# A graph layer with residual layer norm: the second layer's bias added by ScalarE between PSUM and SBUF

**Profile.** The page is one execution under the profiler, slowest core; times in us unless marked ns, Lnnn a source line. Parts: engine busy times, 40 slices in busy tenths (PEclk is TensorE's granted clock), DMA queues, the critical chain, the costliest instruction groups (busy, mean ns, idle before and its releaser), DMA issues.

```text
span 568.6 us, 16493 instructions
## 1 busy us (share of the span) xinstructions
PE 494.2 (87%) x5514; PEld 285.1 (50%) x5514; DVE 514.6 (90%) x1933; ACT 306.2 (54%) x644; POOL 331.6 (58%) x314
## 2 busy tenths in 40 slices
PE   2933757609999999999999999999999999999992
PEld 2933656505555455455555554555555545545550
DVE  7999999843999999999999999999999999999982
ACT  0100000003576676676676766766767767667665
POOL 2000000077777777777877777777778777787300
PEclk9999997758999999999999999999999999999997
DMA  4990000033466656656555656566565555555510
GB/s 100 243 259 13 1 2 2 1 62 60 93 131 151 144 122 157 140 129 150 131 133 139 141 135 139 126 148 142 125 151 124 138 136 142 135 140 124 143 70 37
DMA packets 75700, 66.20 MB, mean 116 GB/s; under 512 B 50600, under 2 KB 51624, under 8 KB 75144
## 3 DMA queue, kind: packets, MB, share of 16 engines
q1 hardware_dynamic: 59200, 43.12, 31.3%
q0 software_dynamic: 9408, 9.80, 11.5%
q10 hardware_dynamic: 7056, 12.85, 6.0%
HBM read 52.78 MB, written 12.95 MB: 116 GB/s over the span
## 4 chain that ended last, share of the span: by engine, by line
PE 76%; DVE 20%; issue 1%; DMA 1%; ACT 1%; POOL 0%; SPq 0%; POOLq 0%; DVEq 0%
PE ps_hid L918 30%; PE ps_hid L912 17%; PE ps_y L931 16%; PE ps_agg L901 13%; DVE room_b L598 10%; DVE room_a L525 2%; DVE room_b L576 1%; DVE upto L571 1%; DVE mates L561 1%; PE ps_y L875 1%; DVE mates L558 1%; DVE mates L556 1%; DVE rank_upto L586 1%; DMA rows_t<-rows_tiled_dram,slot_row 1%; DVE picked L582 0%
## 5 line engine op out<-in xcount | busy, mean ns | idle before, releaser
L461 POOL DMA_INDIRECT rows_t<-rows_tiled_dram,slot_row x294 | 327.5, 1114 | 199.5 <-DVE slot_row L614 109.6
L918 PE MATMUL ps_hid<-agg,w 64*128 64x512 f32 x784 | 176.4, 589 | 0.0
L770 ACT ACTIVATE room_c<-ps_hid,b 128x1024 f32<-128x1024 f32 x98 | 109.1, 1114 | 113.8 <-PE ps_hid L918 113.3
L789 ACT ACTIVATE y_t<-res,shift,rstd 128x64 f32<-128x64 f32 x392 | 135.3, 434 | 0.9 <-DVE shift L688 0.9
L918 PEld LDWEIGHTS ps_hid<-agg,w 64*128 64x128 f32 x784 | 75.9, 187 | 92.3 <-issue 92.3
L645 DVE TENSOR_SCALAR mates<-node_order,local 128x176 bf16<-128x176 bf16 x588 | 113.2, 293 | 0.0
L912 PE MATMUL ps_hid<-x_T,w 64*128 64x512 f32 x392 | 98.4, 621 | 0.0
L931 PE MATMUL ps_y<-room_c,w 128*32 128x256 f32 x1568 | 95.0, 382 | 0.2 <-ACT room_c L770 0.2
L901 PE MATMUL ps_agg<-mates,rows_t 128*64 128x168 bf16 (+1 forms) x588 | 70.1, 246 | 13.4 <-DVE mates L648 13.3
L901 PE MATMUL ps_agg<-mates 128*64 128x168 bf16 (+1 forms) x1176 | 72.9, 242 | 0.0
L931 PEld LDWEIGHTS ps_y<-room_c,w 128*32 128x32 f32 x1568 | 45.9, 109 | 32.8 <-issue 0.8
(11 more groups left out here) (107 smaller groups left out, 342.2 us busy)
## 6 DMA issues: line engine op xcount, KB each, us to landing
x_T<-x_cols_dram SPq DMA_DIRECT2D x49, 256.0 KB, 2.8
x_t<-x_dram SPq DMA_DIRECT2D x49, 256.0 KB
out_dram<-y_t ACTq DMA_DIRECT2D x49, 256.0 KB
rows_t<-rows_dram SPq DMA_DIRECT2D x294, 32.5 KB
room_b<-macro_flat SPq DMA_DIRECT2D x4, 1200.5 KB
rows_t<-rows_tiled_dram,slot_row POOLq DMA_INDIRECT x294
mates<-bin_flat SPq DMA_DIRECT2D x4, 392.0 KB, 6.0
w<-w_dram SPq DMA_DIRECT2D x2, 192.0 KB, 26.0
```

The source lines that it names most:

```text
L461: nc.gpsimd.indirect_dma_start(out=rows_t[m % 3][:, 0, t, :], out_offset=None, in_=rows_tiled[:, :], in_offset=bass.IndirectOffsetOnAxis(a ...
L770: nc.scalar.activation(hid[:, c, :], ps_hid[c][:].rearrange("p a n -> p (a n)"), ACT.Relu, bias=b_1[:, c:c + 1]).then_inc(relu_done, 1)
L789: last = nc.scalar.activation(y_t[b][:, n, :], res[b][:, n, :], ACT.Identity, bias=shift[b][:, n:n + 1], scale=rstd[b][:, n:n + 1])
L918: mm = nc.tensor.matmul(ps_hid[c][:, a, :], w_1[feats, part, c * P:(c + 1) * P], agg[feats, part, :], start=False, stop=part == 1, skip_gr ...
```

**Old kernel.**

| what | value |
|---|---|
| time, median of 3 (lowest to highest) | 569.89 us (569.45 to 570.08) |
| the profiled execution: time, span | 570.36 us, 568.6 us |
| busy over the span: PE, DVE, ACT, POOL | 87%, 90%, 54%, 58% |
| busy from 250 to 550 us: PE, DVE, ACT | 300.0, 284.1, 212.3 us |
| granted TensorE clock from 250 to 550 us, share of full speed | 1.00 |
| shares of the chain that ended last: PE, DVE | 76%, 20% |
| one `turn` (L661), one `add_bias` (L654), mean | 0.70 us, 0.69 us |
| one `stds` (L781), mean | 0.29 us |

**Computes.**

```python
in_agg = segment_sum(edge_feat, receivers)          # (N, 64)
out_agg = segment_sum(edge_feat, senders)           # (N, 64)
upd_in = concatenate([in_agg, out_agg, x], axis=1)  # (N, 192)
hcat = relu(upd_in @ W1 + b1)                       # W1 (192, 256)
y = hcat @ W2 + b2                                  # W2 (256, 64)
out = layernorm(x + y, axis=-1)                     # no scale, no shift
```

**Patch.** DVE no longer adds the bias to x (`add_bias` is gone, and `norm` waits for x's load itself). A new function on ACT, `bias`, reads layer 2's output in PSUM in two halves of 256 columns, adds the bias of each partition's feature, and writes it to a new SBUF tile; DVE's `turn` reads that tile. `bias` of m stands on ACT ahead of `relu` of m+1, thus behind `finish` and the store of m-1. PE's layer 2 waits for `bias` of m-2 where it waited for `turn` of m-2. The tile is single: `bias` of m waits for `turn` of m-1. The bias is loaded by four more small DMAs into a column layout, and every wait for the weights counts them.

```diff
@@ loads
             with nc.allow_non_contiguous_dma(reason="256 values"):
                 sp.dma_start(b_1[:], b1.rearrange("(c p) -> p c", p=P)).then_inc(weights_in, 16)
+                for q in range(4):
+                    sp.dma_start(b_2_cols[q * SLICE:(q + 1) * SLICE], b2.rearrange("(f j) -> j f", j=SLICE)).then_inc(weights_in, 16)
@@ DVE
-            dve.wait_ge(weights_in, 5 * 16)
+            dve.wait_ge(weights_in, 9 * 16)
...
-            def add_bias(k, i):
-                b = i % 2
-                dve.wait_ge(x_in[b], (k * 3 + i // 2) * 16 + 16)
-                nc.vector.tensor_tensor(x_t[b][:], x_t[b][:], b_2[:].unsqueeze(1).to_broadcast([P, 8, D]), ALU.add).then_inc(xb_ready, 1)
-
             def turn(k, i):
                 m, b = k * SIX + i, i % 2
-                dve.wait_ge(y_ready, m + 1)
+                dve.wait_ge(y_biased, m + 1)
                 if from_pair(m, 1):
                     dve.wait_ge(res_ready, m)
-                nc.vector.transpose(turned[:].rearrange("p n (f j) -> p f n j", f=2), ps_y[b][:].rearrange("p (f n i) -> p f n i", f=2, n=8)).then_inc(y_turned, 1)
+                nc.vector.transpose(turned[:].rearrange("p n (f j) -> p f n j", f=2), y_kept[:].rearrange("p (f n i) -> p f n i", f=2, n=8)).then_inc(y_turned, 1)
 
             def norm(k, i):
                 m, b = k * SIX + i, i % 2
                 dve.wait_ge(y_turned, m + 1)
-                dve.wait_ge(xb_ready, m + 1)
+                dve.wait_ge(x_in[b], (k * 3 + i // 2) * 16 + 16)
@@ DVE steady (and the same at the start and in the last steps)
                 norm(k, i)
-                add_bias(*behind_it(k, i))
                 scales(k, i)
@@ ACT
+            def bias(k, i):
+
+                m, b = k * SIX + i, i % 2
+                act.wait_ge(y_ready, m + 1)
+                if from_pair(m, 1):
+                    act.wait_ge(y_turned, m)
+                for f in range(2):
+                    at = slice(f * 256, (f + 1) * 256)
+                    kept = nc.scalar.activation(y_kept[:, at], ps_y[b][:, at], ACT.Identity, bias=b_2_cols[:, f:f + 1])
+                kept.then_inc(y_biased, 1)
@@ ACT steady
                 now = behind_it(k, i)
+                bias(k, i)
                 relu(*now, 0)
                 relu(*now, 1)
                 stds(k, i)
@@ ACT, the last two steps
                 at = (m // SIX, m % SIX)
+                bias(*at)
                 if m < LAST:
                     relu(*behind_it(*at), 0)
                     relu(*behind_it(*at), 1)
@@ PE layer2
                 if from_pair(m, 2):
-                    pe.wait_ge(y_turned, m - 1)
+                    pe.wait_ge(y_biased, m - 1)
```

More of the change, by code:

```diff
@@ L84, in gnn_kernel @@
         b_2 = sb("b_2", [P, D])
+        b_2_cols = sb("b_2_cols", [P, 2])
         eps = sb("eps", [P, 1])
@@ L162, in gnn_kernel @@
         hid = room_c[:, 0:2 * PAIR].rearrange("p (c n) -> p c n", c=2)
+        y_kept = sb("y_kept", [P, MACRO])
         turned = sb("turned", [P, 8, D])
@@ L269, in gnn_kernel @@
         y_ready = sem("y_ready")
+        y_biased = sem("y_biased")
         y_turned = sem("y_turned")
-        xb_ready = sem("xb_ready")
         res_ready = sem("res_ready")
@@ L694, in steady @@
                 norm(k, i)
-                add_bias(*behind_it(k, i))
                 scales(k, i)
             pair_hots(0, 0)
-            add_bias(0, 0)
             pair_hots(0, 1)
@@ L705, in _ @@
                 norm(*at)
-                if m < LAST:
-                    add_bias(*behind_it(*at))
                 scales(*at)
@@ L764, in _ @@
             nc.scalar.copy(slot_bits[:], ps_slots).then_inc(slot_bits_made, 1)
-            act.wait_ge(weights_in, 5 * 16)
+            act.wait_ge(weights_in, 9 * 16)
             def relu(k, i, c):
@@ L884, in _ @@
             nc.tensor.matmul(worst_T[0:1, :], worst[:, 2:3], ident[:], start=True, stop=True).then_inc(worst_turned, 1)
-            pe.wait_ge(weights_in, 5 * 16)
+            pe.wait_ge(weights_in, 9 * 16)
             def gather(k, i):
```

**Outcome.** Slower: a run takes 2.8% more time than it did.

The changed kernel takes 585.23 us (median of four runs, 583.35 to 585.94), the kernel before 569.67 us in the runs beside it. The ratio is 1.0277, with a 95% interval of 1.0259 to 1.0295: slower by 15.6 us, where 573.0 us (572.0 to 577.0) was forecast. The profiled execution took 583.35 us with a span of 581.6 us, 13.0 us longer than the span of before.

What follows compares the result with a forecast made beforehand. The prediction took PE, at 8.71 us a step, to keep setting the pace over a new 8.54 us ring; only the end moves: 569.9 + 3.1 = 573.0 us, 8 times in 10 between 572.0 and 577.0.

Steps and rivals of the forecast that it cites:

- the ring: Steady steps on ACT and DVE: a loop of work the change adds, put at 8.54 us, just under PE's 8.71.
- the 0.69 us of DVE's addition of the bias: DVE's `add_bias`, each step: giving back 0.69 us buys nothing while PE sets the pace.
- these links in this order: ACT and DVE: `finish` of m-1, store's issue, `bias`, `turn`, `norm`, `stds` of m, the copies, `finish` of m.
- Three terms: Ring on ACT and DVE: `finish` 2.76 with issue up to 0.34; `bias` about 0.65; turn to end of var_d 3.38 us.
- The two halves of the bias: `bias` on ACT: about 0.65 us, estimated from a 512-column copy out of PSUM (0.58 us), cut in two.
- Root, handovers and copies: Remaining ring terms on ACT and DVE: root 0.3 us, handovers 0.15 us, copies 0.96 us.
- The margin: Steady steps: ring of 8.54 us against PE's 8.71 us, so steps should keep their length.
- a ring 0.2 us longer: Steady steps: such a ring passes PE's period by a little at each of 48 steps, giving some 575 to 577 us.
- the last pair ends later, by 3.1 us: Kernel's end: last `bias` stands behind the previous `finish` and store's issue; last turn starts about 3.1 us later.
- Two terms: Kernel's end: previous pair's `finish` runs from 557.80 to 560.56 us; last bias ends between 561.2 and 561.6 us.

**Why the prediction missed: the ring was there, but 0.47 us longer than reckoned.**

The main cause of the 15.6 us is where the new ACT operation stands. ACT adds the bias of a pair only after it has scaled the rows of the pair before (`finish`, 2.76 us) and has issued their store. DVE's transpose and statistics wait for that bias, and the next `finish` waits behind the root and the copies that follow them. This ring of ACT and DVE takes 9.01 us in the rolled loop (the engines' loop of six steps in each round), where PE needs 8.71 us, so it sets the pace in PE's place. With the bias put ahead of `finish` on ACT, and all instructions kept, the kernel took 570.8 us, 0.27% over the kernel before, where the changed one is 2.8% over it.

Point by point:

- That PE sets the pace before, and that the 0.69 us of DVE's addition of the bias are worth nothing: right. With that addition left out and nothing in its place, the ratio was 1.0004 (0.9994 to 1.0014).
- That the change adds a ring through ACT and DVE, with these links in this order: right. PE's share of the chain of work that ended last fell from 76% to 5%, and ACT and DVE took its place.
- That the ring takes 8.54 us, "just under PE's 8.71": this step failed. It takes 9.01 us, 0.47 more. Three terms were too small, by 0.67 us together. From the start of `finish` to the start of the bias 3.10 us were reckoned (2.76 and 0.34 for the store's issue), and 3.46 measured; the issue starts only behind the end of `finish`, the bias starts a little behind the end of the issue, and once in six steps the loop's branch comes in. The two halves of the bias were put at 0.65 us; they take 0.84, and 0.87 until the turn starts. Fewer columns don't shorten an instruction in proportion: ACT's `relu`, also with a bias, takes 1.12 us for 1024 columns, the bias 0.47 us for 256. And 3.38 us were taken for DVE's part from the turn to the end of its statistics, which is 0.84 + 2.46 + 0.17 = 3.47 on average. Root, handovers and copies were too large by 0.20 us (1.41 reckoned, 1.21 measured), which hid a part of the error.
- The larger part of the miss is the rolled loop. With ACT's and DVE's steps written out, same order and same work, the ring is 8.68 us, PE keeps its 8.71, and the kernel took 574.1 us, 5.4 us over the kernel before, nearly all of it at the end. The trace of before did not show this cost: no bias followed the store there, and the addition of x followed DVE's turn by 0.73 or 0.74 us in five rolled steps of six. In the changed kernel it follows by 0.92 to 0.95 us in every second step. The kernel before with its second bias left out, where the addition of x has the same new wait for x's load, shows this too, and loses nothing by it because PE sets the pace.
- The margin was not worth a central forecast: 0.17 us between two periods, with an estimate among the terms, where each 0.17 us over PE's period is 8 us in 48 steps. The prediction named a ring 0.2 us longer and put it at 575 to 577 us. By its own figures that ring would be 8.74 us, 0.03 over PE's, and the time 574.4 us; the real excess was 0.30 us a step. Over the 36 rolled steps that is 10.8 us. PE's first 13 steps still run at 8.71 us, on the slack between the engines; the 31 behind them lose 8.6 us and the last one 1.2 us.
- That the last pair ends later, by 3.1 us, since its bias stands behind `finish` of the pair before: right in kind, too small in size. Even with the steps written out, where PE kept its pace, the last turn started 4.50 us after PE's last matmul, and before it was 0.07 us. Two terms were short. The prediction kept the start of that `finish` from the trace of before, 0.46 us ahead of the end of PE's last matmul; it started 0.40 us behind it, as its statistics now come later. And from its start to the last turn about 3.6 us were reckoned and 4.10 measured. In the changed kernel that `finish` starts 1.08 us behind PE's last matmul, and the turn again 4.10 us after it: 5.18 us. With only the store's issue moved behind the bias it was 3.05 us; that this is close to the forecast is chance, as there the store is out of the way.

The Trainium skill has a figure for one term of the ring, the two halves of the bias: "ScalarE: Activation LUTs", section "What ACT_TABLE_LOAD costs", puts an ACTIVATE with a bias read from a [128, 1] operand at about 280 ns plus 0.833 ns a column, with 93 ns of overlap between two in a row. For two halves of 256 columns an estimate by it is 2 x 493 - 93 = 893 ns. The trace has 470 ns for one and 0.84 us for both, and the measurement decides. By that page of the Trainium skill the ring would have been reckoned at about 8.8 us (8.54 - 0.65 + 0.89), over PE's 8.71; this too is an estimate.

What stays open: how much of the 0.33 us of the rolled loop is ACT's own and how much DVE's if only one of them is written out (the links say 0.22 and 0.10), and what share falls to the thresholds, the address and the branch each. That it is the addition's new wait for x's load which costs the 0.10 us on DVE is likely, but no run has this wait alone. And by the stages of the profiles the change costs 14.5 us, by the medians 15.6; the rest is not placed.

**What to carry to other kernels.**

When work moves from a busy engine to an idle one, write down the ring that its place in that engine's order closes, and compare its length with the period of the engine that sets the pace; 58% busy on ACT said nothing here, since the ring through ACT and DVE was the longer one. Take each link as the mean over many steps of the loop as it is run, from start to start, with branches and register work in it, and count the waits that the change itself adds. Here the sum of single links was 0.47 us short, 5% of the period, so a margin of 0.17 us decided nothing; such a case has to be measured. If the ring is too long, put the new operation ahead of whatever it need not wait for: here moving one call took the kernel from 585.2 to 570.8 us, where 569.7 was the time before.

**What the runs showed of the hardware that was not expected.**

- A store's issue is shown as 0.34 us, yet it keeps the next ACT instruction back for more: in the rolled loop the bias starts 3.46 us after the start of `finish` with the issue between them, and 2.66 us with it moved behind, so 0.8 us. With the steps written out and the issue between them it is 3.24 us, still 0.58 us over those 2.66. Part of this is that the issue waits for the end of `finish`, and the bias alone starts 0.1 us ahead of it.
- Rolling six steps into a loop costs 0.33 us a step on this ring (9.01 against 8.68 us), though no busy time shows it (ACT 337.9 and 338.4 us, DVE 489.8 and 488.5). By position in the loop the step is 8.83 or 9.03 us, 9.41 where ACT's branch falls, and 8.93 behind it.
- DVE's transpose takes about the same time from SBUF as from PSUM: 711 ns on average in the changed kernel, 703 in the kernel before.
- DVE's addition of x, which the change made wait for x's load, starts 0.92 to 0.95 us behind the turn in every second step of the rolled loop, and 0.74 or 0.75 us behind it with the steps written out. The load itself is no reason: the one for the addition at 412.82 us was issued at 395.46 us, and where a landing of such a load is shown it came 2.9 us after the issue.
